# An expert slot in the order gate, half of the older down sums, other factor, other half

### Which function is being tuned?

```python
def _moe(x, w, sel, gate_proj, up_proj, down_proj):
    cw = (jax.nn.one_hot(sel, NUM_EXPERTS, dtype=x.dtype) * w[..., None]).sum(1)
    def body(acc, inp):
        g, u, d, we = inp
        y = jax.nn.silu(x @ g.T) * (x @ u.T) @ d.T
        return (acc + we[:, None] * y, None)
...
    return (out + shared).reshape(B, S, H)
...
    g = jnp.einsum('th,ih->ti', xf, gate_w) * gate_s
    u = jnp.einsum('th,ih->ti', xf, up_w) * up_s
    hdn = jax.nn.silu(g) * u
    out = jnp.einsum('ti,hi->th', hdn, down_w) * down_s
```

### Which lines change?

TensorE's slot is split: gate, first pair of the down sums of unit n-2, other factor, second pair. The last gate product signals a semaphore of its own, for which silu waits; the hidden product now waits for the other factor itself. Order within each product, the ring sizes and the banks stay.

```diff
--- before.py
+++ after.py
@@ -211,7 +211,7 @@
         oT_ready, rd_done, ctx_done = sem("oT_ready"), sem("rd_done"), sem("ctx_done")
 
         we_hi, we_lo = sem("we_hi"), sem("we_lo")
-        gu_ready, silu_done, h_done = sem("gu_ready"), sem("silu_done"), sem("h_done")
+        gate_ready, gu_ready, silu_done, h_done = sem("gate_ready"), sem("gu_ready"), sem("silu_done"), sem("h_done")
         h_hi, h_lo = sem("h_hi"), sem("h_lo")
         y_ready, y_added = sem("y_ready"), sem("y_added")
         lT_ready, lT_taken = sem("logitsT_ready"), sem("logitsT_taken")
@@ -585,20 +585,24 @@
                 bank = (BANK_G, BANK_U)[k // CH][n % 2]
                 mm = product(PS[:, bank, :], [w[:, k * P:(k + 1) * P] for w in WE[n % WRING]],
                              [w[:, j, cols_of(half)] for w in XT], start=(j == 0), stop=(j == CH - 1))
-                if k == 2 * CH - 1:
-                    mm.then_inc(gu_ready, 1)
-
-            def gate_up(n):
+                if k % CH == CH - 1:
+                    mm.then_inc((gate_ready, gu_ready)[k // CH], 1)
+
+            def expert_unit(n, sums):
+
                 for k in range(2 * CH):
                     gate_up_part(n, k)
-
-            def down(n):
-                pe.wait_ge(h_lo, n + 1)
-                if n == 0:
+                    if k % CH == CH - 1 and n % FFN_FROM >= 2:
+                        sums(n - 2, (k // CH,))
+
+            def down(n, pairs=range(2)):
+                if 0 in pairs:
+                    pe.wait_ge(h_lo, n + 1)
+                if n == 0 and 0 in pairs:
                     pe.wait_ge(o_taken, GROUPS)
                     pe.wait_ge(router_exp, 1)
                 W, H = WE[n % WRING], HR[n % HRING]
-                for p in range(2):
+                for p in pairs:
                     need(pe, y_added, TPB * (n - 1) + 2 * p + 2 if n else 0)
                     for j in range(2):
                         t = 2 * p + j
@@ -606,15 +610,16 @@
                                      [w[:, 2 * CH * P:] for w in W])
                     mm.then_inc(y_ready, 1)
 
-            def down_sum(n):
+            def down_sum(n, pairs=range(2)):
 
                 half, chunk = half_of(n), (n - FFN_FROM) % FFN_CHUNKS
-                pe.wait_ge(h_lo, n + 1)
-                if n == FFN_FROM:
+                if 0 in pairs:
+                    pe.wait_ge(h_lo, n + 1)
+                if n == FFN_FROM and 0 in pairs:
                     pe.wait_ge(o_taken, 2 * GROUPS)
                 W, H = WE[n % WRING], HR[n % HRING]
                 last = chunk == FFN_CHUNKS - 1
-                for t in range(TPB):
+                for t in range(2 * pairs[0], 2 * pairs[-1] + 2):
                     mm = product(PS[:, (BANK_Y, CHAIN)[half][t // 2], t % 2 * DM:(t % 2 + 1) * DM],
                                  [w[:, t * P:(t + 1) * P] for w in H], [w[:, 2 * CH * P:] for w in W],
                                  start=(chunk == 0 and t % 2 == 0), stop=last, skip=True)
@@ -673,9 +678,7 @@
                 attention_step(0, c)
             for n in range(FFN_FROM):
                 if n:
-                    gate_up(n)
-                if n >= 2:
-                    down(n - 2)
+                    expert_unit(n, down)
                 second_batch_chain(0, n, 6)
                 if n == 8:
                     router_logits(1)
@@ -693,9 +696,7 @@
                 attention_step(1, c)
             for n in range(FFN_FROM, UNITS):
                 if n > FFN_FROM:
-                    gate_up(n)
-                if n >= FFN_FROM + 2:
-                    down_sum(n - 2)
+                    expert_unit(n, down_sum)
                 second_batch_chain(1, n - FFN_FROM, 4)
             for n in range(UNITS - 2, UNITS):
                 down_sum(n)
@@ -997,6 +998,7 @@
 
             def hidden(n):
                 dve.wait_ge(silu_done, n + 1)
+                dve.wait_ge(gu_ready, n + 1)
                 need(dve, h_lo, n - 1)
                 if n < FFN_FROM:
                     ins = dve.tensor_tensor(HF[n % 2], PS[:, BANK_U[n % 2], :], SG[n % 2], ALU.mult)
@@ -1238,7 +1240,7 @@
                                scale=-1.0).then_inc(router_exp, 1)
 
             def silu(n):
-                act.wait_ge(gu_ready, n + 1)
+                act.wait_ge(gate_ready, n + 1)
                 need(act, h_done, n - 1)
                 scale = 1.0 if n < FFN_FROM else SSC[:, (n - FFN_FROM) % FFN_CHUNKS, 0:1]
                 act.activation(SG[n % 2], PS[:, BANK_G[n % 2], :], ACT.Silu, scale=scale).then_inc(silu_done, 1)
```

### Where does the old version spend its time?

One profiled execution on the slowest core, in us unless ns is written; L12 is line 12 of the kernel. 1 busy time (PEld: TensorE's weight loads), 2 busy tenths in 40 slices (PEclk: granted clock), 3 DMA queues, 4 the chain that ended last, 5 costly groups with the idle time before them and its releaser, 6 DMA issues.

```text
span 553.6 us, 9508 instructions
## 1 busy us (share of the span) xinstructions
PE 515.5 (93%) x3272; PEld 389.6 (70%) x3272; DVE 359.5 (65%) x957; ACT 336.1 (61%) x613; POOL 273.4 (49%) x291
## 2 busy tenths in 40 slices
PE   7889999999989899997999999889999997989995
PEld 6866665666644488876888988776667675558885
DVE  4697677767685557579766555877777776425242
ACT  4137678767687647564466454357778767665641
POOL 8175443432422066876768577443443223336673
PEclk9979999999999999999999999979999999899999
DMA  8200000000101022322223222100000000002212
GB/s 271 106 2 0 2 11 1 1 1 1 41 18 30 0 86 72 100 67 77 86 85 87 87 87 85 59 0 2 1 2 2 1 2 1 2 1 86 86 58 76
DMA packets 10414, 24.69 MB, mean 45 GB/s; under 512 B 1664, under 2 KB 3200, under 8 KB 10368
## 3 DMA queue, kind: packets, MB, share of 16 engines
q1 hardware_dynamic: 10368, 24.10, 14.1%
HBM read 23.04 MB, written 1.05 MB: 44 GB/s over the span
## 4 chain that ended last, share of the span: by engine, by line
PE 75%; DVE 11%; ACT 7%; issue 4%; POOL 2%; DMA 0%; DVEq 0%; ACTq 0%
PE psum L336 13%; PE psum L338 12%; PE psum L337 12%; PE psum L468 10%; PE psum L491 9%; PE psum L478 8%; PE psum L403 5%; DVE maxes L807 2%; PE psum L342 2%; ACT probsT L1160 2%; PE psum L644 2%; DVE masked_scores L813 1%; DVE resid L1022 1%; PE psum L455 1%; ACT L1160 1%
## 5 line engine op out<-in xcount | busy, mean ns | idle before, releaser
L1160 ACT ACTIVATE probsT<-psum 128x512 f32<-128x512 f32 (+3 forms) x256 | 128.8, 520 | 70.1 <-PE psum L478 68.3
L1343 POOL TENSOR_TENSOR we_lo<-stage_w,we_hi 128x768 fp32r<-128x768 f32 x46 | 85.1, 1849 | 81.8 <-ACT we_hi L1226 81.6
L468 PE MATMUL psum<-kT,qT 128*128 128x512 f32 (+3 forms) x256 | 108.1, 427 | 11.9 <-DVE maxes L813 5.2
L807 DVE TENSOR_REDUCE maxes<-psum 128x1 f32<-128x512 f32 x128 | 86.0, 685 | 32.1 <-PE psum L468 30.9
L478 PE MATMUL psum<-qT,kT 128*128 128x512 f32 (+3 forms) x256 | 95.4, 383 | 3.4 <-ACT probsT L1160 2.6
L468 PEld LDWEIGHTS psum<-kT,qT 128*128 128x128 f32 x256 | 49.8, 195 | 49.0 <-DVE maxes L807 23.6
L813 DVE CUSTOM_DVE_ANT_0 masked_scores<-psum,causal_mask 128x128 f32<-128x128 f32 (+3 forms) x128 | 60.9, 487 | 27.2 <-PE psum L468 26.6
L336 PE MATMUL psum<-xT_hi,we_hi 128*128 128x512 f32 x184 | 74.5, 405 | 0.5 <-POOL we_lo L1343 0.5
L337 PE MATMUL psum<-xT_lo,we_hi 128*128 128x512 f32 x184 | 73.2, 398 | 0.0
L338 PE MATMUL psum<-xT_hi,we_lo 128*128 128x512 f32 x184 | 73.0, 397 | 0.0
L478 PEld LDWEIGHTS psum<-qT,kT 128*128 128x128 f32 x256 | 49.1, 193 | 24.7 <-ACT probsT L1160 10.9
(11 more groups left out here) (144 smaller groups left out, 1038.5 us busy)
## 6 DMA issues: line engine op xcount, KB each, us to landing
stage_w<-in_stream_w SPq DMA_DIRECT2D x46, 384.0 KB, 3.0
stage_qkv<-in_wqkv SPq DMA_DIRECT2D x2, 768.0 KB, 6.7
resid<-in_x SPq DMA_DIRECT2D x2, 512.0 KB, 5.3
out<-resid SPq DMA_DIRECT2D x8, 128.0 KB, 2.0
b_qkv<-in_bqkv SPq DMA_DIRECT2D x2, 384.0 KB, 5.5
stage_wo<-in_wo SPq DMA_DIRECT2D x2, 256.0 KB, 6.6
b_o<-in_bo SPq DMA_DIRECT2D x2, 128.0 KB, 5.3
rope_tables<-in_rope SPq DMA_DIRECT2D x1, 256.0 KB, 7.8
```

The lines of the kernel that those rows point to most:

```text
L468: mm = pe.matmul(PS[:, BANK_S1[u % 2], 0:keys], QT[g % 2][:, h // 2, qt * P:(qt + 1) * P], KT[g % 2][:, h, 0:keys], start=True, stop=True)
L807: dve.tensor_reduce(MX[g % 2][:, h, qt:qt + 1], PS[:, BANK_S1[u % 2], 0:keys], AX.X, ALU.max).then_inc(s1_reduced, 1)
L1160: act.activation(PT[:, u % NRING, q0:SEQ], PS[:, BANK_S2[u % 2], q0:SEQ], ACT.Exp, scale=SCALE).then_inc(exp_done, 1)
L1343: pool.tensor_tensor(WE[n % WRING][1][:, :], stage_w[n % 2][:, :], WE[n % WRING][0][:, :].bitcast(F32), ALU.subtract).then_inc(we_lo, 1)
```

### How fast was the old version?

| what | value |
|---|---|
| median of three runs | 552.49 us |
| the profiled execution's own time | 555.33 us |
| its span | 553.6 us |
| PE busy | 515.5 us (93%) |
| DVE busy | 359.5 us (65%) |
| ACT busy | 336.1 us (61%) |
| POOL busy | 273.4 us (49%) |
| granted TensorE clock, mean | 0.973 |

### What was expected?

TensorE was taken as the bound where the change acts, with little idle time to win. Terms: 552.5 + 1.4 + 1.5 + 0.5 - 0.4 = 555.5 us; predicted 555.3 us, range 553.2 to 557.0.

### Did it help?

Slower: a run takes 1.1% more time than it did.

The changed kernel takes 558.94 us (558.67 to 559.79, 4 runs) against 552.71 us for the kernel before (4 runs): ratio 1.0114, interval 1.0096 to 1.0131. Measured again beside other experiments, 558.90 us against 553.17 us: 1.0093, interval 1.0071 to 1.0116. It is slower by 5 to 6 us, twice what was forecast and above the range.

The account below looks back on a forecast made before the run.

Parts of the forecast that it names:

- the sign: Whole kernel: slower, chance 0.80; within 0.2% 0.13, faster 0.07.
- No steady slot would lose: Steady expert slot: bank free at 5.3 to 5.4 us, asked for at 5.64; slack shrinks from 1.7 to 0.3 us.
- The router on VectorE: Second batch's router: TensorE, already waiting up to 1.5 us for an addition, leaves 1.4 us further behind.
- A hidden product (unit 20): Hidden product at 289.43, 1.85 us behind its cadence: less 0.3 us of slack, costs about 1.5 us.
- Delays near VectorE's normalisation of the second batch: Near the first normalisation: smaller delays of VectorE may add 0.5 us, as an estimate.
- TensorE's wait for GpSimd's key stack: At the key stack: earlier silu lets GpSimd split earlier and should remove TensorE's 0.4 us wait.
- Layer 1's feed-forward and the end: Second feed-forward and drain at the end: should not move, as their sums wait for no addition.
- The way to the other side: TensorE's and VectorE's waits overlap other work, only the key stack's 0.4 us is won: 552.1 us; no separate chance given.

### Why the prediction had the sign right and the size wrong

The main cause of the slowdown is that in the new order TensorE asks for a PSUM bank 1.41 us after the start of a slot instead of 2.81 us, while VectorE frees it no earlier. By the rows of a steady slot VectorE's slack, the time for which the bank is free before it is asked for, fell from 1.7 us to 0.3 us, and every lateness of VectorE beyond that now stops TensorE. The changed kernel took 558.9 us against 552.7 to 553.2 us. With the old order kept for the units where VectorE has other work (5 to 22), and the new one in all others, it took 553.0 us against 553.7 us; with silu early and the old order everywhere 551.3 us.

- **No steady slot would lose.** Right. A split slot is 4.23 us as before. How thin the slack is shows in the new order with silu waiting for both factors: silu's 0.63 us are in the chain again, a slot takes 4.64 us and the kernel 563.5 us.
- **The router on VectorE was to cost 1.4 us.** Right: TensorE meets a wait that was there before with the other factor (1.41 us) still undone, and fell back 1.46 us from unit 10 to unit 15. The forecast did not see that this wait is itself part collision: three of the router's operations last 1.8 to 1.9 us behind GpSimd in both kernels. In the kernel with the new order and late silu they took 0.18, 0.22 and 0.81 us, and the same stretch took 1.6 us less than in the kernel before.
- **A hidden product (unit 20) that is late by 1.85 us, behind ScalarE's table loads, was to cost 1.5 us.** Right in mechanism, measured 0.94 us. Its lateness went down to 1.24 us: the small operation on the variance ahead of it, 0.77 us before, took 0.17 us after, since GpSimd was no longer in its way.
- **Delays near VectorE's normalisation of the second batch were to cost 0.5 us, an estimate without a row behind it.** This is the step that failed: they cost 2.35 us. VectorE's operations were taken at their durations of before, and they did not keep them. The four normalising operations took 4.06 us instead of 2.53 us, as GpSimd's subtractions now followed each other without a pause, since silu's early start had the weights' high part ready sooner. Two waits added to GpSimd, one of them here, brought them back to 2.53 us and this term to 0.78 us, near the 0.5 us.
- **A term was missing from the forecast.** The same collision hit an operation of the router's end, 1.76 us where it takes 0.23 us undisturbed, and cost 1.16 us at units 17 and 18. The second of the two waits removed all of it. Together they took the kernel from 558.9 us to 555.9 us, and 2.7 us of that is read in the traces.
- **TensorE's wait for GpSimd's key stack was to go, -0.4 us.** Right, and 0.60 us was won, since silu's early start moves GpSimd's split of the weights, and with it the stack, forward: with silu early and the old order 0.60 us was won too, and with the new order and silu late 0.7 us was lost there.
- **Layer 1's feed-forward and the end were to stay the same.** Right: 49.42 us between the hidden products of its first and its last unit, 49.40 us before.
- **The way to the other side was that the undone work is caught up under other waits and only the key stack's wait is won, 552.1 us.** It did not happen with the new order, which had spent the slack: with silu early and the old order the kernel did take 551.3 us (ratio 0.9948, interval 0.9930 to 0.9965), although VectorE's normalisation was held up there just as long (4.08 us).

The sum by the traces is 2.35 + 1.46 + 1.16 + 0.94 - 0.60 = 5.3 us (normalisation, router, its last operations, unit 20, key stack), beside 5.18 us read from unit 3 to unit 33. The forecast had 3.0 us; 2.7 us belongs to the collisions that the two waits removed, and the rest nearly cancels: unit 20 was put 0.6 us too dear and the key stack's gain 0.2 us too small, while the first normalisation costs 0.3 us more than forecast even without a collision, and the router 0.1 us more.

The collision fits the Trainium skill's page "SBUF — State Buffer", section "SBUF: two separate sides": VectorE and GpSimd share one pair of ports as an exclusive lock, and where a VectorE instruction works in a two-port mode, or reads two inputs from SBUF while GpSimd reads SBUF, whichever comes second is blocked for the whole of the other's instruction. The traces agree: the router operation, with both inputs in SBUF, started 0.17 us after GpSimd's and ended 0.09 us after it. The same page's section "Who interferes with whom" says that a VectorE instruction with at most one SBUF input, outside the two-port modes, does not contend. The traces agree for the additions, one input of which is in PSUM: a single one takes 0.47 to 0.49 us wherever it stands in the changed kernel, and the four beside GpSimd's subtraction of 1.85 us took 1.65 us.

### What carries over to other kernels?

Before moving an operation in an in-order queue, work out for each wait in front of it by how much the producer is ahead, and then look in the trace for every place where the producer runs later than usual by more than what will be left; an average slot says nothing of them. Separate the parts of a change that spend slack from those that make it: here the early silu alone won 0.5%, and together with the split order, which spent 1.4 us of slack, it lost 1%. And do not take durations over from the trace before where two engines share a port: an earlier start of GpSimd's work can lengthen a VectorE operation that nobody touched.

### What did the runs show of the hardware?

- A small VectorE operation on SBUF that starts while a GpSimd subtraction runs can last to the end of that subtraction: 1.76 instead of 0.23 us for a 128x64 multiplication, 0.77 instead of 0.17 us for a 128x4 addition. They end 0.02 to 0.1 us after it.
- Where two GpSimd subtractions follow each other without a pause, one waiting VectorE operation gets through between them and the next is held up again: in the normalisation 1.37 and 1.93 us, 4.06 us in all. With a pause of 0.52 us behind the first subtraction only one operation is held up (1.38 us), the other two take 0.40 us each, and the four take 2.53 us.
- TensorE's clock was at its lower level (0.50 granted) for some 3 us at the start of the expert stage in some executions and not in others of the same kernel. Where it happens, the stretch from ScalarE's copy of the last attention output to the gate of unit 3 takes 13.06 instead of 12.36 us.
